# Attention and first in-projection in direct fp32, all their weights resident

## The chip, the cores and the metric

The kernel runs on all eight cores of one Trainium2 chip. The time is device microseconds of the core that ends last. Each core has TensorE (PE, with its own weight loads PEld), VectorE (DVE), ScalarE (ACT), GpSimd (POOL) and SyncE (SP, which here only issues loads and stores); they run side by side and wait for each other by semaphores.

## The reference

Four sequences of 256 tokens with 256 channels go through two layers, each a sum of parallel branches around a Mamba-type mixer and a mixture of experts. Two cores share one sequence. What the change touches is the beginning:

```
xn  = layernorm(x);  hn = rmsnorm(xn) * ln1_w
q = hn @ wq (32 heads of 64);  k, v = hn @ wk, hn @ wv (8 heads)
attn = softmax(causal(q k^T / 8));  h = xn + (attn v) @ wo
proj = xn @ in_proj_w.T          # gate 512, conv 512 + 64 + 64, dt 8
conv = silu(depthwise conv of 4 taps);  dt = softplus(dt + bias)
t = rmsnorm(h);  router: top 2 of 8 experts, then experts of 1024
```

Behind it come the scan of layer 0, the eight experts, and the whole of layer 1 (its own in-projection, scan and 16 experts).

## The kernel before

Three blocks follow each other, with a barrier of all engines between them: `attention_block` (L605, attention and in-projection of layer 0, router, gather of the tokens of each expert), `experts0_block` (L1388, 32 steps of expert weights with the scan woven in), `layer1_block` (L1891). In each block every engine has its own list, written by hand, in the order in which the code stands; nothing is planned at run time. All PSUM is one tensor of eight banks.

**Products.** fp32 values are split into a high and a low part in fp32r, and three matmuls replace one (`product3`, L68). Weights land in a ring of four raw slots; ACT makes the high part (`split_w`, L825), DVE (the first three) or POOL (seven, and two halves of the in-projection weights) the low part (`split_rest`, L682); split weights of queries and outputs live in rings of eight units. The activations are split too: `hn`, `xn`, and each unit's output (`split_o`, L597, on DVE).

**The attention loop.** 16 units u of two heads. On PE a unit is `turn_a` (transposes of probabilities), now and then tiles of the in-projection, `project_q(u+3)`, `project_o(u-2)`, `turn_b`, `scores(u+2)`, `heads_out(u)`. ACT copies outputs (L570) and transposes (L564), makes the exponentials (L556), copies queries (L549), splits weights. DVE copies the second transposes (L595), normalises (L589), takes maxima (L577, L578) and negates and scales them (L580). The second transposes share bank 6 with the outputs; queries have a half of bank 4.

**The in-projection** (`MixerIn`) has ten tiles: dt with C, B, then conv and gate in turn. Tiles 0 to 3 are made within the loop (units 11, 12 and 15), 4 to 7 behind it, 8 and 9 behind the router. ACT takes a conv tile by two instructions (L357, L358), a gate tile by a Silu (L372), and softplus of dt by exponential and logarithm; DVE does the convolution (L449).

**Behind the loop.** DVE sums the residual (L964), normalises (L970), PE turns the rows (L691), the router's scores follow (L151), its maximum is L162; then ranks, slots, one-hot (L252), gather (L1038) in two groups; the second group waits for all four gates. The first expert matmul is L1074.

**Loads.** All from SP, in order: x, the ten weight pieces (from the fifth on when a slot is free), the in-projection weights after the sixth, experts0 weights 3 to 6 of seven slots, then 0 to 2 when the last split is done, the layer-1 in-projection weights (L712, into the place of those of layer 0, when these are split), the out-projection, the decays of dt through DRAM (`mixer.sp`). Four places ahead are loaded for the experts of layer 1 during the last steps of experts0.

Of the kernel before, what the change touches and what calls it, by code (L numbers as in the profile page):

```python
# [255 lines left out]
class MixerIn:  # L256
# [5 lines left out]
    def __init__(self, nc, sb, sem, name, banks, at, w, xn, cw, bias, dcol, mup, conv_outs, gate_s, dt, expo, cp, dt_tile, DT, tiles,  # L262
                 da_dram, own, gate_own, Q, padded):
# [6 lines left out]
        self.padded = padded  # L270
        self.cw_last = sb(name + "_cw_last", [P, nconv])
# [17 lines left out]
    def with_gate(self, n):  # L289

        return n + 1 < len(self.tiles) and self.tiles[n + 1][0] == "gate" and self.at[n + 1][0] == self.at[n][0]
# [8 lines left out]
    def readers(self, n):  # L300

        kind, _, _, i = self.tiles[n]
        same = sum(1 for t in self.tiles[:n + 1] if t[0] == kind)
        out = [] if kind == "dt" else [(self.conv_took if kind == "conv" else self.gate_took, same)]
        return out + ([(self.dt_took, 1)] if i == self.dt_tile and kind != "gate" else [])
# [22 lines left out]
    def pe(self, pe, n):  # L328

        kind, c0, m, i = self.tiles[n]  # L330
        f = slice(c0, c0 + m)
        before = [i for i in range(n) if self.at[i][0] == self.at[n][0] and not (i == n - 1 and self.with_gate(i))
                  and not (kind == self.tiles[i][0] == "gate")]
        if before:

            for semaphore, count in self.readers(before[-1]):
                pe.wait_ge(semaphore, count)
# [11 lines left out]
    def act_take(self, act, j):  # L349
# [5 lines left out]
        act.wait_ge(self.projected, n + self.with_gate(n - 1))  # L355
# [13 lines left out]
    def act_gate(self, act, i):  # L369
        n = self.tile_of("gate", i)  # L370
        act.wait_ge(self.projected, n)
        self.nc.scalar.activation(self.gate_s[:, i], self.bank(n - 1)[:, 0:self.n_gate], ACT.Silu,  # L372
                                  scale=self.mup[0]).then_inc(self.gate_took, 1)

    def act_all_gates(self, act):

        n = self.tile_of("gate", NE1 - 1)
        b, _ = self.at[n - 1]
        act.wait_ge(self.projected, n)
        self.nc.scalar.activation(self.gate_s[:].rearrange("p i t -> p (i t)"), self.banks[:, b], ACT.Silu, scale=self.mup[0]).then_inc(self.gate_took, 1)  # L380

    def act_dt(self, act):
        n = self.tile_of("dt" if self.dt_tile < 0 else "conv", self.dt_tile)
        act.wait_ge(self.projected, n)
# [69 lines left out]
class Attention:  # L454
# [7 lines left out]
    WU = 8  # L462

    def __init__(self, nc, sb, sem, banks, hn, wq, wo, k_t, v_tok, ident, ident_bf, mask_bf):
# [4 lines left out]
        self.mx, self.nb, self.rs, self.ri = (sb(s, [P, 2, 4]) for s in ("mx", "nb", "rs", "ri"))  # L469
        self.o_hi, self.o_lo = sb("o_hi", [P, self.OS, T], F32R), sb("o_lo", [P, self.OS, T], F32R)  # L470
        self.ps_s = banks[:, 0:4].rearrange("p (u h) n -> p u h n", u=2)
        self.ps_q, self.ps_t = banks[:, 4, 0:T], banks[:, 5]

        self.ps_tb, self.ps_o = banks[:, 6, 0:T], banks[:, 6, T:2 * T]
        self.ps_h = banks[:, 7].rearrange("p (t n) -> p t n", t=TT)
        (self.q_made, self.q_taken, self.s_made, self.maxed, self.nb_made, self.exp_made, self.inverted, self.p_made,
         self.ta_made, self.tb_made, self.pta_copied, self.ptb_copied, self.o_made, self.o_his, self.o_los, self.wo_made) = (
            sem(s) for s in ("q_made", "q_taken", "s_made", "maxed", "nb_made", "exp_made", "inverted", "p_made",
                             "ta_made", "tb_made", "pta_copied", "ptb_copied", "o_made", "o_his", "o_los", "wo_made"))
# [4 lines left out]
    def project_q(self, pe, u):  # L484
        nc, (wq_hi, wq_lo), (hn_hi, hn_lo) = self.nc, self.wq, self.hn

        wait_after(pe, self.q_taken, u)
        for k in range(KH):
            c = slice(k * P, (k + 1) * P)
            mm = product3(nc, self.ps_q, wq_hi[:, u % self.WU, c], wq_lo[:, u % self.WU, c], hn_hi[:, k], hn_lo[:, k], k == 0, k == KH - 1)  # L490
        mm.then_inc(self.q_made, 1)

    def project_o(self, pe, u):
        nc, (wo_hi, wo_lo) = self.nc, self.wo
        pe.wait_ge(self.o_los, u + 1)
        for t in range(TT):
            tok = slice(t * P, (t + 1) * P)
            mm = product3(nc, self.ps_h[:, t], self.o_hi[:, u % self.OS, tok], self.o_lo[:, u % self.OS, tok], wo_hi[:, u % self.WU], wo_lo[:, u % self.WU],
                          u == 0 and t == 0, u == self.NU - 1 and t == TT - 1)
        mm.then_inc(self.wo_made, 1)  # L500
# [25 lines left out]
    def turn_b(self, pe, u):  # L526

        wait_after(pe, self.ptb_copied, u)
        wait_after(pe, self.o_los, u)
# [4 lines left out]
    def heads_out(self, pe, u):  # L534
        nc = self.nc
        pe.wait_ge(self.pta_copied, u + 1)
        pe.wait_ge(self.ptb_copied, u + 1)
        for h in range(2):
# [6 lines left out]
    def take_q(self, act, u):  # L545
# [3 lines left out]
        self.nc.scalar.activation(self.q[:, u % self.QS], self.ps_q, ACT.Copy).then_inc(self.q_taken, 1)  # L549

    def exps(self, act, u):
# [3 lines left out]
        for n, (h, src, dst) in enumerate(self.parts):  # L555
            op = self.nc.scalar.activation(self.probs[:, u % 2, dst], self.ps_s[:, u % 2, h, src], ACT.Exp, bias=self.nb[:, u % 2, n:n + 1],  # L556
                                           scale=self.SCALE, accum_out=self.rs[:, u % 2, n:n + 1])
# [8 lines left out]
    def take_o(self, act, u):  # L566
# [3 lines left out]
        self.nc.scalar.activation(self.o_hi[:, u % self.OS], self.ps_o, ACT.Copy).then_inc(self.o_his, 1)  # L570

    def maxima(self, dve, u):
# [4 lines left out]
        nc.vector.reduce_max(self.mx[:, u % 2, 0:2], ps[:, :, 0:T], axis=X)  # L577
        nc.vector.reduce_max(self.mx[:, u % 2, 2:4], ps[:, :, T:T + P], axis=X).then_inc(self.maxed, 1)  # L578
        dve.wait_ge(self.maxed, u + 1)
        nc.vector.tensor_scalar(self.nb[:, u % 2], self.mx[:, u % 2], -self.SCALE, None, ALU.mult).then_inc(self.nb_made, 1)  # L580
# [16 lines left out]
    def split_o(self, dve, u):  # L597
        dve.wait_ge(self.o_his, u + 1)
        self.nc.vector.tensor_tensor(self.o_lo[:, u % self.OS], self.ps_o, self.o_hi[:, u % self.OS].bitcast(F32), ALU.subtract).then_inc(self.o_los, 1)  # L599


EARLY = 4 * Attention.WU * KH * P


def attention_block(nc, new, io, banks, k, early, experts, later):  # L605
# [5 lines left out]
    with ExitStack() as ctx:  # L611
        sb, sem = new(ctx)
        ident, eps = k["ident"], k["eps"][:, 0:1]
        x_res, xn_hi, xn_lo, t_hi, t_lo = (k[s] for s in ("x_res", "xn_hi", "xn_lo", "t_hi", "t_lo"))
        xn, hn, h_tok, t_tok = (sb(s, [P, TT, H]) for s in ("xn", "hn", "h_tok", "t_tok"))
        hn_hi, hn_lo = sb("hn_hi", [P, KH, T], F32R), sb("hn_lo", [P, KH, T], F32R)
        t_t = sb("t_t", [P, KH, T])
        k_t, v_tok = k["kv"][:, 0:KT * T].rearrange("p (m t) -> p m t", m=KT), k["kv"][:, KT * T:].rearrange("p (t n) -> p t n", t=TT)
        ident_bf, mask_bf = sb("ident_bf", [P, P], BF16), sb("mask_bf", [P, T + P], BF16)
        RAW, RW = 4, KH * NKV * D  # L620
        raw = k["raw"][:, 0:RAW * RW].rearrange("p (s n) -> p s n", s=RAW)
        in_raw = k["in_raw"][:, 0:KH * PROJ0].rearrange("p (k n) -> p k n", k=KH)

        shared = sb("shared", [P, 2, max(2 * RW, KH * PROJ0)], F32R)
        wk, wv = (tuple(shared[:, i, n * RW:(n + 1) * RW].rearrange("p (k n) -> p k n", k=KH) for i in range(2)) for n in range(2))
        in0 = tuple(shared[:, i, 0:KH * PROJ0].rearrange("p (k n) -> p k n", k=KH) for i in range(2))

        WQ = Attention.WU * KH * P
        wq, wo = (tuple(early[:, first + i * WQ:first + (i + 1) * WQ].rearrange("p (u n) -> p u n", u=Attention.WU) for i in range(2))
                  for first in (0, EARLY - 2 * WQ))  # L630
        flat = lambda pair: tuple(w.rearrange("p a b -> p (a b)") for w in pair)
        G = Attention.WU // UNITS
        units = lambda pair, g: tuple(w[:, g % G * UNITS:(g % G + 1) * UNITS].rearrange("p a b -> p (a b)") for w in pair)
        of_k = lambda name: io[name].rearrange("(k p) n -> p k n", p=P)
        groups = lambda name, g: io[name][g * UNITS:(g + 1) * UNITS].rearrange("u p n -> p u n")

        order = [("wk", 0), ("wq_tiles", 0), ("wv", 0), ("wq_tiles", 1), ("wo_tiles", 0), ("wq_tiles", 2), ("wo_tiles", 1), ("wq_tiles", 3), ("wo_tiles", 2), ("wo_tiles", 3)]
        shared_by = {"wk": wk, "wv": wv}
        weights = [(of_k(name), flat(shared_by[name])) if name in shared_by else (groups(name, g), units(wq if name == "wq_tiles" else wo, g))
                   for name, g in order]  # L640
        NW = len(weights)
        weights_of = lambda name, g: order.index((name, g))

        split_at = {0: weights_of("wo_tiles", 0), 1: weights_of("wq_tiles", 2), 2: weights_of("wo_tiles", 1), 5: weights_of("wq_tiles", 3),
                    7: weights_of("wo_tiles", 2), 11: weights_of("wo_tiles", 3)}
        IN0_AT = (7, 8)

        DT_AT, B_AT = Attention.NU - 5, Attention.NU - 4
        ON_DVE = 3
        ld = [sem(f"ld{i}") for i in range(RAW)]  # L650
        (ld_x, ld_small, ld_in0, w_his, w_los, w_los_pool, in0_his, in0_los, constants, xn_made, hn_made, x_turned, hn_turned, xn_his, hn_his, xn_los, hn_los,
         k_made, k_took, v_made, v_took, h_made, t_made, t_turned, t_taken, t_his, t_los, added, spread, w_halved) = (sem(s) for s in (
            "ld_x", "ld_small", "ld_in0", "w_his", "w_los", "w_los_pool", "in0_his", "in0_los", "constants", "xn_made", "hn_made", "x_turned", "hn_turned",
# [1642 lines left out]
```

## Time and profile before

| what | us |
|---|---|
| median of 3 runs (lowest, highest) | 327.36 (326.99, 328.14) |
| the profiled execution | 326.89 |
| its span on the slowest core, core 0 | 325.1 |
| span of the eight cores | 320.1 to 325.1 |
| PE busy on core 0 | 274.6 (84%) |
| DVE, ACT, POOL busy on core 0 | 163.9, 141.4, 25.4 |

The span runs from the first to the last instruction of a core; the profiled execution has 1.8 us more around it. Starts are microseconds from the span's beginning. PEclk is the granted clock of TensorE as a share of the full one: 1.00 is 2.4 GHz, 0.50 is 1.2 GHz. A matmul that stands in the program as one instruction can be several in the trace: a direct fp32 one is two, an fp32r one is one. In the timeline, `x4` joins four equal instructions, and the time is from the start of the first to the end of the last, the matmuls overlapping in the pipeline.

### The profile page before, as it was taken

How to read it: one execution, taken by the hardware profiler on the slowest of the kernel's cores; microseconds unless marked ns; L12 is line 12 of the kernel's file. 1: busy time of each engine (PE TensorE's matmuls, PEld its weight loads, DVE VectorE, ACT ScalarE, POOL GpSimd, SP SyncE). 2: the span in 40 equal slices, each digit the busy share in tenths (PEclk: the TensorE clock that was granted, in tenths of full speed). 3: DMA queues.
4: the chain of work that ended last, by engine and by line, in shares of the span. 5: the costliest groups of instructions: out<-in, count | busy, mean ns of one | idle time of the engine just before them, and what ended most of it. 6: DMA issues, size and time to landing. Idle time of an engine off the chain costs nothing. (4 is left out here: it accounts for less than half of the span.)

```text
span 325.1 us, 5169 instructions; the slowest of 8 cores (320.1 to 325.1 us)
## 1 busy us (share of the span) xinstructions
PE 274.6 (84%) x1898; PEld 225.5 (69%) x1898; DVE 163.9 (50%) x412; ACT 141.4 (43%) x360; POOL 25.4 (8%) x23
## 2 busy tenths in 40 slices
PE   0697889979778767899999999999960997999993
PEld 0685677657657664799999897999940674656682
DVE  2746778787665789013351164123324288880231
ACT  1757866866753765222223222022120677522230
POOL 0005222180200000000000000000002000000000
PEclk9999999999997967699999999999995599999999
DMA  7889800000096000156688788672772739200000
GB/s 155 291 220 319 305 21 0 2 0 3 8 293 226 0 3 0 65 175 222 207 274 284 262 253 247 225 255 94 276 277 84 323 69 316 90 0 2 3 0 16
DMA packets 13652, 47.64 MB, mean 147 GB/s; under 512 B 1320, under 2 KB 6712, under 8 KB 12344
## 3 DMA queue, kind: packets, MB, share of 16 engines
q1 hardware_dynamic: 13192, 45.99, 43.0%
q10 hardware_dynamic: 432, 1.28, 1.5%
q8 instruction: 17, 0.28, 0.3%
q14 instruction: 11, 0.09, 0.1%
HBM read 47.10 MB, written 0.17 MB: 145 GB/s over the span
## 5 line engine op out<-in xcount | busy, mean ns | idle before, releaser
L1074 PE MATMUL banks<-t_kv,t_raw 128*128 128x128 f32 x512 | 64.8, 281 | 1.6 <-PEq L2138 1.6
L1074 PEld LDWEIGHTS banks<-t_kv,t_raw 128*128 128x128 f32 x512 | 62.4, 196 | 4.8 <-issue 3.8
L1131 DVE TENSOR_TENSOR t_x_g<-t_x_r,banks 128x256 f32<-128x256 f32 x32 | 13.5, 422 | 68.7 <-ACT t_x_r L1119 68.6
L1119 ACT ACTIVATE t_x_r<-banks 128x256 f32<-128x256 f32 x32 | 12.3, 384 | 72.7 <-PE banks L1074 72.7
L1086 PE MATMUL banks<-t_raw,t_x_g 128*128 128x256 f32 x128 | 33.0, 381 | 0.1
L556 ACT ACTIVATE t_probs<-banks,t_nb 128x256 f32<-128x256 f32 (+1 forms) x64 | 26.0, 423 | 6.6 <-DVE t_nb L580 6.5
L1086 PEld LDWEIGHTS banks<-t_raw,t_x_g 128*128 128x128 f32 x128 | 21.9, 191 | 2.1 <-DVE t_x_g L1131 0.5
L685 POOL TENSOR_TENSOR t_early<-t_raw,t_early 128x1024 fp32r<-128x1024 f32 x7 | 16.7, 2382 | 62.8 <-ACT t_early L827 62.8
L589 DVE TENSOR_SCALAR t_probs<-t_probs,t_ri 128x256 f32<-128x256 f32 (+1 forms) x64 | 18.6, 355 | 0.6
L595 DVE COPY t_pt_b<-banks 128x256 f32<-128x256 f32 x16 | 6.8, 425 | 15.3 <-PE banks L531 15.3
L1835 DVE SCALAR_TENSOR_TENSOR t_x_g<-t_x_r,t_w_router,banks 128x176 f32<-128x176 f32 x16 | 5.6, 392 | 16.3 <-ACT t_x_r L1823 16.3
L556 ACT ACTIVATION_READ_ACCUMULATOR t_probs<-banks,t_nb 128x1 f32 x64 | 13.3, 208 | 0.0
L522 PE MATMUL banks<-t_small,t_probs 128*128 128x128 f32 x32 | 8.9, 303 | 4.8 <-DVE t_probs L589 4.3
L564 ACT ACTIVATE t_pt_a<-banks 128x512 f32<-128x512 f32 x16 | 9.6, 601 | 6.9 <-PE banks L523 6.9
L577 DVE TENSOR_REDUCE t_mx<-banks 128x2 f32<-128x512 f32 x16 | 11.0, 686 | 2.5 <-PE banks L514 2.5
L79 PE MATMUL banks<-t_x_t,t_in_raw 128*128 128x256 f32 (+2 forms) x44 | 11.5, 419 | 0.8 <-ACT t_x_t L2021 0.8
L531 PE MATMUL banks<-t_small,t_probs 128*128 128x128 f32 x32 | 6.3, 279 | 6.7 <-DVE t_o_lo L599 6.7
L541 PE MATMUL banks<-t_pt_a,t_kv 128*64 128x256 f32 x64 | 10.5, 404 | 1.2 <-DVE t_pt_b L595 1.2
L570 ACT ACTIVATE t_o_hi<-banks 128x256 fp32r<-128x256 f32 x16 | 6.2, 388 | 12.0 <-PE banks L542 11.9
L510 PE MATMUL banks<-t_kv,t_q 64*128 64x256 f32 x64 | 11.2, 428 | 0.0
L580 DVE TENSOR_SCALAR t_nb<-t_mx 128x4 f32<-128x4 f32 x16 | 10.7, 670 | 0.5
L70 PE MATMUL banks<-t_hn_hi,t_early 128*128 128x256 f32 x32 | 10.5, 328 | 0.0
(334 smaller groups left out, 595.5 us busy)
## 6 DMA issues: line engine op xcount, KB each, us to landing
t_raw<-in_x_w SPq DMA_DIRECT2D x32, 768.0 KB, 5.1
t_raw<-in_x_w SPq DMA_DIRECT2D x4, 1088.0 KB, 5.7
t_x_raw<-in_x_w SPq DMA_DIRECT2D x4, 1088.0 KB, 10.8
t_raw<-in_wq_tiles SPq DMA_DIRECT2D x4, 512.0 KB, 10.6
t_raw<-in_wo_tiles SPq DMA_DIRECT2D x4, 512.0 KB, 6.7
t_in_raw<-in_in_w SPq DMA_DIRECT2D x1, 1344.0 KB, 14.6
t_in_raw<-in_in_w SPq DMA_DIRECT2D x1, 1160.0 KB, 10.9
t_s_delta<-in_delta SPq DMA_DIRECT2D x1, 1024.0 KB, 6.8
```

Of the source, the lines that this page charges most:

```text
L70: nc.tensor.matmul(out, w_hi, x_hi, start=start, stop=False)
L79: return nc.tensor.matmul(out, w[0], x[0], start=start, stop=stop)
L510: nc.tensor.matmul(ps[:, h, 0:T], q[rows[h], P:T], self.k_t[rows[h], m, :], start=True, stop=False)
L556: op = self.nc.scalar.activation(self.probs[:, u % 2, dst], self.ps_s[:, u % 2, h, src], ACT.Exp, bias=self.nb[:, u % 2, n:n + 1], scale=s ...
L577: nc.vector.reduce_max(self.mx[:, u % 2, 0:2], ps[:, :, 0:T], axis=X)
L580: nc.vector.tensor_scalar(self.nb[:, u % 2], self.mx[:, u % 2], -self.SCALE, None, ALU.mult).then_inc(self.nb_made, 1)
L589: op = nc.vector.tensor_scalar(p, p, self.ri[:, u % 2, n:n + 1], None, ALU.mult)
L685: engine.tensor_tensor(lo, raw[:, n % RAW], hi.bitcast(F32), ALU.subtract).then_inc(done, 1)
L1074: mm = self.nc.tensor.matmul(self.ps_uv[s % 2][:, (i * JS0 + j) * CAP:(i * JS0 + j + 1) * CAP], raw[:, first:first + P], self.buf["x"][:, ...
L1086: mm = self.nc.tensor.matmul(self.ps_ye[e % 2][:, 0:H], b["g"][:, s % 2, j * CAP:(j + 1) * CAP], self.raw(s)[:, UV0 + j * H:UV0 + (j + 1) ...
L1119: self.nc.scalar.activation(self.buf["r"][:, s % 2], self.ps_uv[s % 2][:, 0:JS0 * CAP], ACT.Relu).then_inc(self.relued, 1)
L1131: self.nc.vector.tensor_tensor(self.buf["g"][:, s % 2], self.buf["r"][:, s % 2], self.ps_uv[s % 2][:, JS0 * CAP:], ALU.mult).then_inc(self ...
```

## The change

- Queries, keys, values, output projection and the first in-projection are plain fp32 matmuls on unsplit weights and activations; the splits on ACT, DVE and POOL go.
- The ten weight pieces have places of their own; SP issues all loads at once without a wait: x, ten pieces, in-projection weights, ten (before seven) slots of experts0, the out-projection. The layer-1 in-projection weights are issued when all ten tiles are made, ahead of the decays.
- The loop's order on PE: `turn_a`, `turn_b`, `project_o(u-2)`, `project_q(u+3)`, `scores(u+2)`, `heads_out(u)`. Second transposes share bank 4 with the queries, so `turn_b` waits for the copy of q and `project_q` for the copy of the transposes. The scale goes to the copy of q; the maximum is negated as it is taken.
- In-projection tiles, now C with dt, B, four conv, four gate, in pairs of a bank: 0 and 1 in the last unit ahead of `heads_out`, 2 and 3 behind output 14, 4 and 5 behind output 15, 6 and 7 behind the turned rows and ahead of the router, 8 and 9 behind it. All of ACT's and DVE's part of them stands behind the loop; the convolution of tile 1 goes behind the router's weights.
- The gather's second group no longer waits for the gates; gates are made two at a time, behind the copies of the gathered tokens.
- Seven places, not four, are loaded ahead for layer 1's experts, and there SP issues the out-projection and the rest of the experts ahead of the decays.

The core of the diff:

```diff
     def project_q(self, pe, u):
...
         wait_after(pe, self.q_taken, u)
+
+        wait_after(pe, self.ptb_copied, u - 2)
         for k in range(KH):
-            mm = product3(nc, self.ps_q, wq_hi[:, u % self.WU, c], wq_lo[:, u % self.WU, c], hn_hi[:, k], hn_lo[:, k], k == 0, k == KH - 1)
+            mm = nc.tensor.matmul(self.ps_q, self.wq(u)[:, k * P:(k + 1) * P], self.hn[:, k], start=k == 0, stop=k == KH - 1)
...
     def turn_b(self, pe, u):
 
         wait_after(pe, self.ptb_copied, u)
-        wait_after(pe, self.o_los, u)
+        pe.wait_ge(self.q_taken, min(u + 3, self.NU))
...
@@ attention_block, SP
-            sp.wait_ge(in0_los, KH)
+            for n, (name, g) in enumerate(order):
+                dram = dram_of(name, g)
+                sp.dma_start(weights[:, n].rearrange("p (a n) -> p a n", n=dram.shape[2]), dram).then_inc(ld[n], 16)
+            sp.dma_start(in_raw, io["in0_w"].rearrange("(k p) n -> p k n", p=P)).then_inc(ld_in0, 16)
+            later(sp)
+            sp.dma_start(k["w_out0"][:], io["out0_w"].rearrange("(k p) n -> p k n", p=P)).then_inc(k["ld_out0"], 16)
+
+            sp.wait_ge(mixer.projected, NT)
             sp.dma_start(k["in_raw"].rearrange("p (k n) -> p k n", k=KH), io["in1_w"].rearrange("(k p) n -> p k n", p=P)).then_inc(k["ld_in1"], 16)
...
@@ attention_block, PE
                 a.turn_a(pe, u)
+                a.turn_b(pe, u)
+                if u >= 2:
+                    if (u - 2) % UNITS == 0:
+                        loaded(pe, "wo_tiles", (u - 2) // UNITS)
+                    a.project_o(pe, u - 2)
                 if u + 3 < a.NU:
...
                     a.project_q(pe, u + 3)
...
                 if u + 2 < a.NU:
                     a.scores(pe, u + 2)
+                if u == a.NU - 1:
+
+                    pe.wait_ge(ld_in0, 16)
+                    pe.wait_ge(a.exp_made, a.NU)
+                    mixer.pe(pe, 0)
+                    mixer.pe(pe, 1)
                 a.heads_out(pe, u)
             a.project_o(pe, a.NU - 2)
+            for n in range(2, 4):
+                mixer.pe(pe, n)
             a.project_o(pe, a.NU - 1)
 
-            pe.wait_ge(a.exp_made, a.NU)
-            pe.wait_ge(a.pta_copied, a.NU)
-            for n in range(4, 8):
+            for n in range(4, 6):
                 mixer.pe(pe, n)
+            pe.wait_ge(mixer.conv_took, 2)
+            pe.wait_ge(mixer.dt_took, 1)
             pe.wait_ge(t_made, 1)
             turn_rows(pe, banks[:, 0], t_tok).then_inc(t_turned, 1)
+            for n in range(6, 8):
+                mixer.pe(pe, n)
             pe.wait_ge(t_taken, 1)
             router.pe(pe)
...
             pe.wait_ge(mixer.conv_took, len(conv_outs))
-            pe.wait_ge(mixer.gate_took, NE0)
             experts.pe_gather(pe, 1)
+
+            pe.wait_ge(mixer.gate_took, 2)
...
@@ attention_block, ACT
             a.take_o(act, a.NU - 1)
+            mixer.act_dt(act)
+            mixer.act_take(act, 0)
+            mixer.act_dt_exp(act)
+            mixer.act_take(act, 1)
             mixer.act_dt_log(act)
             mixer.act_take(act, 2)
             norm_h.act(act)
...
@@ attention_block, DVE
-            a.split_o(dve, a.NU - 1)
-            mixer.dve_convolve(dve, 1)
+            mixer.dve_dt(dve)
+            mixer.dve_convolve(dve, 0)
+            mixer.dve_dt_sum(dve)
             dve.wait_ge(a.wo_made, a.NU)
             nc.vector.tensor_tensor(h_tok[:], a.ps_h, xn[:], ALU.add).then_inc(h_made, 1)
...
+            mixer.dve_convolve(dve, 1)
             mixer.dve_convolve(dve, *mixer.turns[2])
...
@@ Experts0, Experts1, layer1_block
-    RAW = 7
+    RAW = 10
...
-    PLACES = (5 * W0 + 896, 4 * W0 + 256, 0, W1)
+    PLACES = (2 * W1, 3 * W1, 4 * W1, 5 * W1, 6 * W1, 0, W1)
...
             sp.dma_start(scan.delta[:], io["delta1"]).then_inc(scan.delta_loaded, 16)
-            experts.sp(sp, range(experts.AHEAD, experts.AHEAD + 2))
+            end.sp(sp)
+            experts.sp(sp, range(experts.AHEAD, experts.NS))
             mixer.sp(sp)
             scan.load_decays(sp)
-            end.sp(sp)
-            experts.sp(sp, range(experts.AHEAD + 2, experts.NS))
```

## Rows read from the trace of the kernel before

**Rows 1.** Cores: span of each, mean granted clock of TensorE

```profile
core 0: 325.1 us, clock 0.945
...
core 7: 323.8 us, clock 0.960
```

**Rows 2.** Windows of core 0: stretch, its length, busy us (instructions), clock, DMA

```profile
24.80:101.60 76.80, 64.64 (x521) 48.50 (x519) 55.93 (x152) 54.35 (x180) 22.03 (x9) 1.00 0.37 118
101.60:117.10 15.50, 12.57 (x81) 11.47 (x82) 10.12 (x26) 9.18 (x15) 0.00 (x0) 0.84 0.07 24
117.10:132.10 15.00, 9.35 (x34) 6.90 (x34) 11.84 (x38) 7.19 (x17) 0.28 (x2) 0.61 0.01 2
132.10:240.20 108.10, 108.00 (x782) 100.21 (x782) 33.27 (x68) 23.85 (x55) 0.00 (x0) 0.98 0.67 224
```

**Rows 3.** Windows of core 2, tail and experts, the same columns

```profile
100.90:114.20 13.30, 10.37 (x82) 9.27 (x83) 10.05 (x27) 9.10 (x15) 0.00 (x0) 1.00 0.10 30
114.20:130.10 15.90, 9.62 (x34) 7.04 (x33) 11.81 (x39) 7.25 (x18) 0.27 (x2) 0.68 0.00 1
130.10:236.20 106.10, 106.04 (x782) 98.35 (x782) 33.27 (x68) 23.82 (x55) 0.00 (x0) 1.00 0.76 229
```

**Rows 4.** Timeline of PE, one unit: start, us, engine, line, operation, tiles

```profile
50.45 0.33 PE L522 MATMUL banks<-t_small,t_probs 128*128 128x128 f32 x1
...
50.86 0.37 PE L70 MATMUL banks<-t_hn_hi,t_early 128*128 128x256 f32 x1
...
52.38 0.38 PE L531 MATMUL banks<-t_small,t_probs 128*128 128x128 f32 x2
52.69 0.70 PE L510 MATMUL banks<-t_kv,t_q 64*128 64x256 f32 x4
...
54.78 0.33 PE L522 MATMUL banks<-t_small,t_probs 128*128 128x128 f32 x1
```

**Rows 5.** Groups by line in the loop of core 0: count, busy us, mean ns

```profile
L685 POOL TENSOR_TENSOR t_early<-t_raw,t_early 128x1024 fp32r<-128x1024 f32 x7 | 16.7, 2382 | 62.8 <-ACT t_early L827 62.8
...
L827 ACT ACTIVATE t_early<-t_raw 128x1024 fp32r<-128x1024 f32 x7 | 7.6, 1080 | 0.0
```

**Rows 6.** Timeline of core 0, late units (bracket: idle before, and releaser)

```profile
83.67 3.10 DVE L589 TENSOR_SCALAR t_probs<-t_probs,t_ri 128x256 f32<-128x256 f32 x4
...
97.38 0.33 PE L522 MATMUL banks<-t_small,t_probs 128*128 128x128 f32 x1 [0.44 <-DVE t_probs L589]
```

**Rows 7.** Timeline of PE, direct fp32 at the higher and at the lower clock

```profile
151.69 1.03 PE L1086 MATMUL banks<-t_raw,t_x_g 128*128 128x256 f32 x4
...
253.36 5.63 PE L79 MATMUL banks<-t_x_t,t_in_raw 128*64 128x256 f32 x12 [0.78 <-ACT t_x_t L2021]
```

**Rows 8.** Timeline of PE at the first keys

```profile
12.76 0.55 PE L744 MATMUL banks<-t_hn_hi,t_shared 128*128 128x256 f32 x1 [1.85 <-DVE t_shared L685]
```

**Rows 9.** Timeline of PE on core 7, the first turn of unit 0

```profile
25.93 0.27 PE L522 MATMUL banks<-t_small,t_probs 128*128 128x128 f32 x1
```

**Rows 10.** Timeline of core 2 behind the loop

```profile
105.82 1.28 ACT L393 ACT_TABLE_LOAD   x1
...
106.17 1.49 DVE L449 SCALAR_TENSOR_TENSOR t_b_dt<-t_m_padded,t_small,t_b_dt 64x256 f32<-64x256 f32 x3
...
107.11 0.41 ACT L393 ACTIVATE t_m_dt_l<-t_m_dt_u 8x256 f32<-8x256 f32 x1
...
107.55 0.39 ACT L357 ACTIVATE t_m_padded<-banks 128x256 f32<-128x256 f32 x1
107.59 0.68 DVE L964 TENSOR_TENSOR t_h_tok<-banks,t_xn 128x512 f32<-128x512 f32 x1
...
107.95 0.56 ACT L358 ACTIVATE t_conv_x<-banks,t_small,t_m_cw_last 128x256 f32<-128x256 f32 x1
...
111.73 0.66 PE L691 MATMUL banks<-t_small,t_t_tok 128*128 128x128 f32 x4 [1.61 <-DVE t_t_tok L970]
```

**Rows 11.** DMA issue of the layer-1 input weights: KB, us to landing

```profile
t_in_raw<-in_in_w SPq DMA_DIRECT2D x1, 1344.0 KB, 14.6
```

More of the change, by code:

```diff
@@ L287, in bank, with made @@
         return self.banks[:, b, first:first + (self.n_gate if self.tiles[n][0] == "gate" else T)]
-    def with_gate(self, n):
-        return n + 1 < len(self.tiles) and self.tiles[n + 1][0] == "gate" and self.at[n + 1][0] == self.at[n][0]
+    def made(self, n):
+        return self.group[n][-1] + 1
     def by_chunk(self, ap):
@@ L302, in readers @@
         kind, _, _, i = self.tiles[n]
-        same = sum(1 for t in self.tiles[:n + 1] if t[0] == kind)
-        out = [] if kind == "dt" else [(self.conv_took if kind == "conv" else self.gate_took, same)]
-        return out + ([(self.dt_took, 1)] if i == self.dt_tile and kind != "gate" else [])
+        if kind == "gate":
+            gates = [group for group in dict.fromkeys(self.group.values()) if self.tiles[group[0]][0] == "gate"]
+            return [(self.gate_took, gates.index(self.group[n]) + 1)]
+        out = [(self.conv_took, sum(1 for t in self.tiles[:n + 1] if t[0] == "conv"))] if kind == "conv" else []
+        return out + ([(self.dt_took, 1)] if i == self.dt_tile else [])
     def sp(self, sp):
@@ L331, in pe @@
         f = slice(c0, c0 + m)
-        before = [i for i in range(n) if self.at[i][0] == self.at[n][0] and not (i == n - 1 and self.with_gate(i))
-                  and not (kind == self.tiles[i][0] == "gate")]
+        before = [i for i in range(self.group[n][0]) if self.at[i][0] == self.at[n][0]]
         if before:
-            for semaphore, count in self.readers(before[-1]):
-                pe.wait_ge(semaphore, count)
+            for i in self.group[before[-1]]:
+                for semaphore, count in self.readers(i):
+                    pe.wait_ge(semaphore, count)
         tok = self.gate_own if kind == "gate" else slice(0, T)
@@ L595, in take_pt_b, with attention_block @@
         self.nc.vector.tensor_copy(self.pt_b[:, u % 2].rearrange("p h q -> p (h q)"), self.ps_tb).then_inc(self.ptb_copied, 1)
[L597 to L605, printed above, removed]
+def attention_block(nc, new, io, banks, k, experts, later):
     UNITS = 4
@@ L625, in attention_block @@
[L625 to L631, printed above, removed]
@@ L639, in attention_block @@
-        weights = [(of_k(name), flat(shared_by[name])) if name in shared_by else (groups(name, g), units(wq if name == "wq_tiles" else wo, g))
-                   for name, g in order]
-        NW = len(weights)
+        NW = len(order)
+        weights = sb("weights", [P, NW, RW])
         weights_of = lambda name, g: order.index((name, g))
-        split_at = {0: weights_of("wo_tiles", 0), 1: weights_of("wq_tiles", 2), 2: weights_of("wo_tiles", 1), 5: weights_of("wq_tiles", 3),
-                    7: weights_of("wo_tiles", 2), 11: weights_of("wo_tiles", 3)}
@@ L646, in attention_block @@
[L646 to L651, printed above, removed]
+        chunk = lambda name, g, n: weights[:, weights_of(name, g)].rearrange("p (a n) -> p a n", n=n)
+        wk, wv = chunk("wk", 0, NKV * D), chunk("wv", 0, NKV * D)
+        wq = lambda u: chunk("wq_tiles", u // UNITS, KH * P)[:, u % UNITS]
@@ L673, in attention_block, with loaded @@
         block = ctx.enter_context(nc.Block())
[L675 to L685 removed]
+        def loaded(eng, name, g):
+            eng.wait_ge(ld[weights_of(name, g)], 16)
         def turn_rows(pe, bank, src):
```

222 lines of the change are left out of this document (63 added, 159 removed).

## The prediction, made before the changed kernel was run

> **What bounds the kernel now.** I read the cores first, then the stages of the slowest one, then the order of time inside the stage that the change touches. The eight cores do the same work; core 0 ends last with the lowest mean clock [rows 1]. On it the attention loop, from the first turn of unit 0 to that of unit 15, is 76.8 us with TensorE (PE) busy for 64.64, so some 12 us of it are gaps; from there to the router's maximum 15.5, from there to the first expert 15.0, then 108.1 of experts in which PE is never idle [rows 2]. Core 2 needs 13.3, 15.9 and 106.1 for the last three [rows 3]: the same instructions, with the clock at 1.00 where core 0 shows 0.84 and 0.98. So the loop and the tail behind it are open to this change; experts0 and layer 1 read the same weights and run the same matmuls, and only their clock at the start and their loads can differ.
>
> Inside the loop, a unit without any weight split is packed: first turn 0.41, the two projections together 1.52, second turn 0.31, scores and heads 2.09, in all 4.33 [rows 4]. The mean over 15 units is 76.8/15 = 5.12. The extra comes with the splits: seven of 1.08 on ScalarE (ACT) ahead of the exponentials, and seven of 2.38 on GpSimd (POOL) [rows 5]; beside a POOL one the normalisation of four pieces took 3.10 on VectorE (DVE) [rows 6], and the next turn waits for that. In-projection tiles in units 11, 12 and 15 lengthen it too.
>
> **Part by part.**
>
> Head. Keys started at 12.76 after 1.85 of waiting for a weight split [rows 8]. With direct fp32 that split is gone and keys wait for the turned input only: I take 11.9. Then fp32 instructions. Four of 256 columns took 1.03 at the higher clock, 0.22 apart; twelve took 5.63 at the lower, 0.47 apart or a little less [rows 7]. One product over 256 channels is two chunks of two instructions, so four, where three products in fp32r made six at half the price. In order: keys 0, eight at 0.43, to 15.4; q0, partly at the lower clock, to 17.0; keys 1, eight at 0.22, to 18.7; scores 0 and q1, 1.7, to 20.4; values, eight of 512 columns at 0.43, to 23.9; scores 1 and q2 to about 26.2. Loop start was 24.8 [rows 2]: **+1.4**. Bounds: 0 if the missing ACT and DVE work lets keys start earlier still, +3 if the lower clock lasts to the values.
>
> Loop. Splits, the rounding of the output's remainder on DVE and the negated maximum go; all loads are out at the start into tiles of their own, so no ring is waited for. PE per unit becomes 0.41 + 0.31 + 8 x 0.22 = 1.74 for both projections + 2.09, and 0.1 for one more change between steps: **4.65**, against 4.33 in an undisturbed unit. Direct fp32 thus costs PE 0.3 a unit and takes away the gaps. Where a projection or the scores are missing, the chain turn, copy, exponentials, normalisation decides; unit 14, without q, in-projection or scores, took 101.59 - 97.38 = 4.2 [rows 2, 6]. Sum: units 0 and 1 at 4.2, eleven at 4.65, unit 13 at 4.25, unit 14 at 4.2 = 68.0 against 76.8: **-8.8**. Bounds: 15 x 4.33 = 65 (projections hidden in waits) and 15 x 4.9 = 73.5, if the new wait bites: project_q and the second turn now share a bank, so q waits for DVE's copy of the second turn with only project_o (0.87) between, and scores, heads and the next turn are queued behind it on PE. DVE is idle when the second turn ends, so I count the copy as covered.
>
> Tail up to the router. What the loop gives is partly taken back here, as eight of ten in-projection tiles stand behind the last unit's scores. From the first turn of unit 15, PE does 0.41 + 0.31 + 0.87 (o 13) + 1.74 (tiles 0, 1) + 0.8 (heads) = 4.1; o 14, tiles 2 and 3, o 15 bring it to 7.7, and the residual sum on DVE starts at 8.2. On core 2 it started 6.7 behind that turn [rows 3, 10]. ACT is later still: after its copy of the last heads at 4.75 come three small ones of 0.41, three tile takes of 0.56 with a copy of about 0.4 ahead of each, two table loads of 1.28 and the root 0.3 [rows 10], together 7.0, so the root ends at 11.75. Add 1.15 for reciprocal and scaling and PE turns the rows at 12.9, where core 2 had 10.8 [rows 3, 10]. Tiles 6 and 7 stand ahead of the router: 0.65 + 1.74 + 1.1 gives 16.4 at the higher clock, and 19.1 if all of that runs at the lower. PE has waited some 3 us before it, and core 0's tail shows 0.84 [rows 2], so I take **17.8**, against 15.5 before.
>
> Loads of tables in a row weigh here. The table load at 105.82 was followed by its function 1.29 later [rows 10], nothing between. The Trainium skill, "ScalarE: Activation LUTs", What ACT_TABLE_LOAD costs, prices a switch at 2.66 us, load and drain; by it the two switches would cost 2.8 more than I count (an estimate from that page). That would be 328.6; the row shows no drain behind a load, so it gets no chance of its own, and the sum follows the row.
>
> Router to experts. The convolution of 1.49 [rows 10] that DVE did before the residual moves behind the router weights; the gathers lose their wait for the gates. With both ends, 15.0 (all hidden, core 0) and 15.9 + 1.5 = 17.4 (none hidden, core 2) [rows 2, 3], I take **16.7**, as DVE has no gap there to hide it.
>
> Sum for core 0: 26.2 + 68.0 + 17.8 + 16.7 = 128.7 for the first expert, before 132.1: **-3.4**.
>
> Clock into the experts. Core 0 entered them at the lower level and took 108.1, core 2 at the higher and took 106.1: 2.0 [rows 2, 3]. With the gates no longer waited for, PE ends its gathers some 5 us before the experts start, so I expect every core to start them at the lower level. The price is 0 to 3.5 (7 us at half speed); core 0 already pays 2.0, and the slowest of eight I put at 2.7: **+0.7**. The Trainium skill, "TensorE: Matmul & The Clock Gate", Part 1, calls the throttled level the default that activity lifts; by that all eight would pay here, and the two cores shown have gone one way each.
>
> Which core ends last. Core 0's lead in lateness came from its clock in the tail; with all of them there, the late starter decides: core 7 began the loop at 25.93, core 0 at 24.8 [rows 2, 9]: **+1.1**.
>
> Loads. Ten expert slots instead of seven fill while the loop runs, and experts0 had no PE idle: 0, bounds 0 to +0.5. The last stage's earlier prefetch of seven experts: its start waits for no load in this trace, 0, bounds -1 to 0. The layer-1 input weights are now loaded only when the last tile is done, ahead of the decay store on SP: counted as hidden; a rival below.
>
> Total: -3.4 + 0.7 + 1.1 = -1.6 on the profiled 326.89, so 325.3. The median of the runs shown is 327.36, 0.47 above the profiled one: **325.8**.
>
> **Rivals.**
>
> Clock kept. If PE's tiles and gathers hold the higher level through the tail, the router comes at 16.4 (-1.4) and the experts cost 2.7 less: 325.8 - 4.1 = 321.7. For it: core 2 did so in the stretch to the router. Against: longer waits of PE than core 2 had.
>
> Lower clock throughout, the slower side. From the wait for the normalised rows on, PE stays at the lower level until 7 us into the experts: router at 19.1 (+1.3), experts 1.4 more, residual sum 0.4 more as tiles 2 to 5 run slow: 328.9. It decides once the drop comes before tiles 6 and 7 on the core that starts late. For it: core 0's tail; against: seven of eight cores ended earlier than core 0.
>
> SP queue. Layer-1 weights, 1344 KB, took 14.6 to land behind other loads [rows 11]. Issued about 3.6 after the router, with the decay store and the barrier (3.7) behind them, they end 21.9 after it against 16.7: +5.2, 331. It decides once they take over 9.4; for it the row, against: the queue is empty by then.
>
> Longer loop. The bank wait costs 0.25 in each of eleven units, +2.8: 328.6. For it: the copy is bare of slack by a few tenths; against: DVE lost three operations per unit.
>
> **How the numbers follow.** Forecast 54% (its own range 324.0 to 327.5), clock kept 15%, lower clock 17%, SP queue 6%, longer loop 8%. 0.3%, about what a measurement here tells from no change, is 1 us: faster is below 326.4, slower above 328.3. Of the forecast's 54, 35 lie below 326.4, 16 between and 3 above; clock kept is all faster (15), and some 2 of the rest; the lower clock and the longer loop are split between no change (10) and slower (13), the queue is slower (6). That is 0.52, 0.26, 0.22. The range from 322.2 to 329.4 leaves out the queue and the outer parts of the clock cases.
>
> **What would show it.** Loop start near 26.2, unit starts 4.65 apart with PE idle nowhere else; ACT's Sqrt load ending after the residual sum is ready; the router's maximum 16 to 19 behind the last unit's turn; gathers done before the last convolution; the first experts at the lower level on most cores. The forecast is wrong if units come below 4.4 or above 4.9, if the clock holds through the tail, or if SP's decay loads end the stage.

## The result: a third of a per cent slower, and where it went

The changed kernel takes 328.27 us (median of 20 runs, 327.45 to 329.12); the kernel before, run beside it on the same chip, 327.17. The ratio is 1.0036, 95% interval 1.0025 to 1.0047. Forecast were 325.8 us, a ratio of 0.995. So it lost 1.1 us where 1.6 were to be won. Medians are over all runs; ratios and intervals leave out the runs in which one die showed a lower granted clock than the other and took longer.

The profiled execution took 328.91, and its slowest core is core 3, which also began the loop last. Its stages, cut at the same events as [rows 2] and [rows 3] (start of the loop, first turn of unit 15, router's maximum, first expert, last down product of the experts, end); the columns are stretch, length, busy time of each engine with its instructions, clock, DMA:

```profile
27.70:96.40 68.70, 65.47 (x455) 45.77 (x453) 37.82 (x121) 43.06 (x165) 0.00 (x0) 1.00 0.39 130
96.40:114.60 18.20, 14.65 (x71) 11.98 (x71) 8.57 (x22) 11.80 (x21) 0.00 (x0) 0.89 0.01 1
114.60:131.30 16.70, 9.02 (x30) 6.72 (x30) 13.16 (x41) 7.17 (x15) 0.36 (x2) 0.70 0.23 83
131.30:239.10 107.80, 107.73 (x782) 99.97 (x782) 33.25 (x68) 23.82 (x55) 0.00 (x0) 0.98 0.69 223
239.10:326.70 87.60, 66.11 (x404) 46.23 (x403) 40.81 (x94) 34.59 (x69) 2.43 (x6) 0.90 0.22 71
```

The loop went from 76.8 [rows 2] to 68.7, and TensorE is busy for 65.5 of that: its gaps shrank from 12.2 us to 3.2. The tail to the router grew from 15.5 on core 0, 13.3 on core 2 [rows 2, 3], to 18.2. All of this is close to the forecast. The row that is not is the last one. Core 0 had 325.1 - 240.2 = 84.9 for the rest in the kernel before [rows 1, 2]; it is 87.6 now, and on core 0 of the changed kernel it is 88.0:

```profile
128.30:236.50 108.20, 108.11 (x782) 100.33 (x782) 33.25 (x68) 23.88 (x55) 0.00 (x0) 0.98 0.74 222
236.50:324.50 88.00, 66.26 (x403) 46.38 (x403) 40.81 (x94) 34.63 (x69) 2.44 (x6) 0.90 0.24 71
```

PE does the same work there, 66.0 us before and 66.3 now. What lies between is the seam of two blocks. Core 0 of the changed kernel, timeline of all engines from the last down product on (start, length, engine, line, operation; in brackets the idle time before it and who ended it):

```profile
236.50 0.80 SPq L2079 DMA_DIRECT2D t_raw<-in_x_w  x2
...
238.06 0.28 PE L1005 MATMUL banks<-t_x_ys_lo,t_x_ot 128*128 128x256 f32 x1
...
239.82 0.69 DVE L1405 TENSOR_TENSOR t_x_res<-banks,t_x_res 128x512 f32<-128x512 f32 x1
247.01 0.33 SPq L1856 DMA_DIRECT2D t_s_delta<-in_delta  x1
...
247.07 0.15 DVE L399 TENSOR_SCALAR t_m_acol<-t_small 64x1 f32<-64x1 f32 x1 [6.56 <-PEq L2045]
```

PE's last matmul is over at 238.3, DVE's last sum at 240.5, and nothing runs until 247.0. The bracket names PE's own queue. What it does is seen in the view by source line; the columns are minimum, median and maximum in ns, then first and last start. First the kernel before, core 0, then the changed one, core 0:

```profile
L1452 PEldq COMPARE_BRANCH  x1: 3901/3901/3901, 242.2 to 242.2; - x1
```

```profile
L1359 PEldq COMPARE_BRANCH  x1: 6947/6947/6947, 238.5 to 238.5; - x1
```

It is the branch around the code for lists longer than an expert's slots, the last thing in PE's list before the barrier. On the eight cores it took 3.7 to 4.8 us before and 6.1 to 7.3 now. ACT and DVE have the same branch in their lists, and it takes them 0.05 and 0.08 us in both kernels; ACT's in the changed one:

```profile
L1391 ACTq COMPARE_BRANCH  x1: 50/50/50, 237.4 to 237.4; - x1
```

Behind the barrier, core 0 needs 77.5 to the end in both kernels. So the last stage itself is unchanged, and the loss stands in one branch. The first row of the timeline is the suspect: two prefetches for layer 1's experts, issued 0.03 and 0.40 us behind the end of the last down product. The kernel before issued its last one 1.2 us ahead of that end, 0.8 ahead of that product's start.

### The profile page after: what moved, and what is told of

Read it like the earlier page. It is cut to its first block and busy times, and to the rows that moved or that the text cites. A ratio compares the mean times of both kernels' runs of the same rounds, so it can differ in the third digit from the quotient of the medians.

```text
span 326.7 us, 4918 instructions; the slowest of 8 cores (322.0 to 326.7 us)
## 1 busy us (share of the span) xinstructions
PE 279.9 (86%) x1802; PEld 222.8 (68%) x1802; DVE 140.5 (43%) x374; ACT 129.6 (40%) x346; POOL 3.4 (1%) x14
## 5 line engine op out<-in xcount | busy, mean ns | idle before, releaser
L487 PE MATMUL banks<-t_hn_t,t_weights 128*128 128x256 f32 x64 | 17.5, 397 | 1.2 <-DVE t_pt_b L590 1.2
L495 PE MATMUL banks<-t_weights,t_o 128*128 128x256 f32 x64 | 16.6, 381 | 0.0
L584 DVE TENSOR_SCALAR t_probs<-t_probs,t_ri 128x256 f32<-128x256 f32 (+1 forms) x64 | 16.1, 316 | 0.6
L574 DVE TENSOR_REDUCE t_nb<-banks 128x2 f32<-128x512 f32 x16 | 11.0, 686 | 11.5 <-PE banks L510 11.5
L567 ACT ACTIVATE t_o<-banks 128x256 f32<-128x256 f32 x16 | 6.2, 387 | 24.4 <-PE banks L539 24.4
L487 PEld LDWEIGHTS banks<-t_hn_t,t_weights 128*128 128x128 f32 x64 | 11.8, 198 | 4.2 <-issue 1.6
L580 DVE RECIPROCAL t_ri<-t_rs 128x4 f32<-128x4 f32 x16 | 2.8, 178 | 25.6 <-ACT t_probs L553 25.6
L1742 DVE SCALAR_TENSOR_TENSOR t_x_g<-t_x_r,t_w_router,banks 128x176 f32<-128x176 f32 x16 | 5.6, 391 | 16.3 <-ACT t_x_r L1730 16.3
L79 PE MATMUL banks<-t_xn_t,t_in_raw 128*128 128x256 f32 (+2 forms) x40 | 12.3, 460 | 0.0
L1877 PE MATMUL banks<-t_small,t_shared 128*128 128x128 f32 x4 | 1.1, 434 | 12.5 <-DVE t_shared L1980 12.5
L495 PEld LDWEIGHTS banks<-t_weights,t_o 128*128 128x128 f32 x64 | 11.0, 190 | 1.0 <-issue 0.2
```

What stands on the lines that cost most here:

```text
L79: return nc.tensor.matmul(out, w[0], x[0], start=start, stop=stop)
L487: mm = nc.tensor.matmul(self.ps_q, self.wq(u)[:, k * P:(k + 1) * P], self.hn[:, k], start=k == 0, stop=k == KH - 1)
L495: mm = nc.tensor.matmul(self.ps_h[:, t], self.o[:, u % self.OS, tok], self.wo(u), start=u == 0 and t == 0, stop=u == self.NU - 1 and t == ...
L574: nc.vector.reduce_max(self.nb[:, u % 2, 0:2], ps[:, :, 0:T], axis=X, negate=True)
L584: op = nc.vector.tensor_scalar(p, p, self.ri[:, u % 2, n:n + 1], None, ALU.mult)
```

## The experiments

Two theories were to be told apart first. **Instruction load**: the branch jumps to code that has to be fetched, and the fetch waits behind the prefetches in the DMA engines. **Place of the code**: the branch costs more because the program is another one. The other runs test the tail and the clock.

**e1, the two late prefetches moved to the start of the last stage.**

```diff
-            for s, last in enumerate((24, 25, 27, 28, 29, 31, 31)):
+            for s, last in enumerate((24, 25, 27, 28, 29)):
...
             end.sp(sp)
-            experts.sp(sp, range(experts.AHEAD, experts.NS))
+            experts.sp(sp, range(5, experts.NS))
```

> The changed kernel, but its last two prefetches of layer-1 experts, which wait for the last down product of experts0, are issued at the start of the last stage. Theory (instruction load behind the prefetch): PE's branch at the end of experts0, 6.1 to 7.0 us in the changed kernel and 3.9 to 4.8 before, falls to 4 or less, the time from the last down product to the end goes from 88.0 to 85.4 or less, ratio to the kernel before about 0.996. Rival (the branch costs more because of where its code lies): branch still 6 to 7, ratio 1.004.

Measured: 324.39 us, ratio 0.9931 (0.9905 to 0.9957). The branch takes 3.4 to 3.9 on the eight cores, and the time from the last down product to the end 84.2 to 84.6 (85.9 to 88.0 in the changed kernel). Core 0, the branch and the DMA queues' traffic from 236 to 244 us (the columns are packets, MB, share of 16 engines):

```profile
L1359 PEldq COMPARE_BRANCH  x1: 3456/3456/3456, 239.3 to 239.3; - x1
```

```profile
q1 hardware_dynamic: 24, 0.07, 2.2%
q8 instruction: 2, 0.03, 1.6%
q14 instruction: 2, 0.02, 0.8%
```

With two prefetches, core 0 of the changed kernel, from 236 to 246 us:

```profile
q1 hardware_dynamic: 287, 2.23, 72.9%
q8 instruction: 1, 0.02, 1.0%
q14 instruction: 2, 0.02, 0.5%
```

Some kilobytes of instructions stand beside 2.2 MB of weights on the same 16 engines. Everything else of the change is in e1, and it is 1.0% faster than the changed kernel: those two issues cost 3.4 us of it, and decide the sign of the whole.

**e2, the same fault put into the kernel before.**

```diff
-            for s, last in enumerate((27, 27, 29, 30)):
+            for s, last in enumerate((27, 27, 31, 31)):
```

> The kernel before, with the last two of its four prefetches of layer-1 experts held until the last down product of experts0, as in the changed kernel. Theory (instruction load behind the prefetch): PE's branch grows from 3.9 to 4.8 us to 6 to 7, ratio 1.007. Rival (place of the code): branch as before, ratio 1.000.

Measured: 330.14 us, 1.0097 (1.0064 to 1.0130); the branch takes 6.5 to 7.8 on the eight cores. Core 0:

```profile
L1452 PEldq COMPARE_BRANCH  x1: 6641/6641/6641, 237.5 to 237.5; - x1
```

The code is that of the kernel before, instruction for instruction but for a wait's count, so the place of the code is out as a reason.

**e7, the kernel before with no prefetch in flight at that point.**

```diff
-            for s, last in enumerate((27, 27, 29, 30)):
+            for s, last in enumerate((27, 27, 29)):
...
-            experts.sp(sp, range(experts.AHEAD, experts.AHEAD + 2))
+            experts.sp(sp, range(3, experts.AHEAD + 2))
```

> The kernel before, with the last of its four prefetches (issued 0.8 us ahead of the last down product) moved to the start of the last stage, so that none is in flight at the end of experts0. Theory (instruction load behind the prefetch): branch from 3.7 to 4.8 us down to 3.4 to 3.9 as in e1, last down product to end 84.8 instead of 85.4: ratio 0.998. Rival (one prefetch is hidden anyway): branch and time as before, 1.000.

Measured: 327.01 us, 0.9968 (0.9948 to 0.9988); branch 3.4 to 3.9, last down product to end 84.5 to 84.8 (84.0 to 85.2 in the kernel before). The kernel before had been paying this wait too, in a smaller size.

**e10 and e8, one and three late prefetches in the changed kernel.**

```diff
-            for s, last in enumerate((24, 25, 27, 28, 29, 31, 31)):
+            for s, last in enumerate((24, 25, 27, 28, 29, 31)):
...
-            experts.sp(sp, range(experts.AHEAD, experts.NS))
+            experts.sp(sp, range(6, experts.NS))
```

```diff
-            for s, last in enumerate((24, 25, 27, 28, 29, 31, 31)):
+            for s, last in enumerate((24, 25, 27, 28, 31, 31, 31)):
```

> The changed kernel with one, not two, prefetches held until the last down product; the other is issued at the start of the last stage. Theory (the instruction load waits for the bytes queued): branch half way between 3.6 us of e1 and 6.8 of the changed kernel, 5.2 or less. Rival (a price for any transfer that is in flight when the branch is reached, whatever is queued behind it, as three prefetches showed with 7.3): 6.5 or more.

> The changed kernel with three, not two, prefetches held until the last down product. Theory (the instruction load waits behind all bytes queued): branch one transfer longer, 9 to 10 us instead of 6.1 to 7.3, ratio 1.012. Rival (a fixed price as soon as any transfer is in flight): branch 6 to 7, ratio 1.004.

Measured, one: 326.68 us, 0.9982 (0.9950 to 1.0014), branch 4.9 to 6.1. Three: 329.28 us, 1.0029 (1.0008 to 1.0049), branch 6.4 to 8.7. Core 0 of each:

```profile
L1359 PEldq COMPARE_BRANCH  x1: 5287/5287/5287, 238.1 to 238.1; - x1
```

```profile
L1359 PEldq COMPARE_BRANCH  x1: 7756/7756/7756, 239.8 to 239.8; - x1
```

The means over the cores are 3.6, 5.4, 6.8 and 7.3 us for none, one, two and three. Neither the wait for all bytes (9 to 10 expected for three) nor a fixed price (6.5 or more expected for one) describes this: each of the first two loads lengthens the wait. Of the third that cannot be said: other traces with two late loads have means of 7.0 to 7.3 (e2, e3, e4), and e8 is no slower than the changed kernel.

The traces also show what the branch waits for. On all eight cores of all twelve traces exactly one packet of 16 KB (0.02 MB in the view) on the instruction queue q8 starts while PE is in the branch. The branch ends 1.3 to 1.6 us behind the end of that packet, in 94 of the 96 branches (0.8 and 1.2 in the other two); this fixed distance is the tie between them, as no run took the fetch itself away. What differs is when the packet starts: in the mean 1.1 us into the branch in e1, 2.9 with one late load, 4.3 in the changed kernel, 4.8 with three. Core 0 of e1, from 240.25 to 240.50 us (the branch runs from 239.3 to 242.8), then core 0 of the changed kernel, from 243.00 to 243.25 (the branch runs from 238.5 to 245.4):

```profile
q8 instruction: 1, 0.02, 25.2%
```

```profile
q8 instruction: 1, 0.02, 40.0%
```

So the 3.2 us between e1 and the changed kernel are the later start of one fetch of instructions. The Trainium skill, "DMA: Bandwidth & Descriptors", Queues, rings and completion order, says that an engine takes its queues in turn, a packet of each; by that a fetch would wait for packets in hand, not for all that is queued. The trace agrees where two or three loads are late: 29 to 106 packets of weights start between the fetch and the end of the branch, in the changed kernel and e8. With one late load, e10, there are at most 4, so the fetch started when the load was all but through. A packet of weights takes 0.33 us at the median, so the added wait is as long as several of them; what sets its length is open.

**e4, e5: the clock at the start of the experts.** Both add unread fp32 matmuls behind the second gather, e4 eight to the changed kernel, e5 five to e1.

```diff
             experts.pe_gather(pe, 1)
+            for _ in range(8):
+                nc.tensor.matmul(banks[:, 7], ident, wv[:, 0], start=True, stop=True)
```

> The changed kernel, with eight matmuls of 512 columns in fp32 added behind the second gather, whose results nobody reads; they fill some 7 of the 7.5 us that PE waits ahead of the experts. Theory (the lower clock in the first experts comes from that wait): experts 105.9 us instead of 107.3 to 107.8 on every core, ratio 0.998 to 0.999. Rival (the level there does not follow from what PE did just before): experts 107.5, ratio 1.004, or above if the added work delays the barrier.

> The kernel of e1 with five matmuls of 512 columns behind the second gather, whose results nobody reads (some 4.3 us at the higher clock, where eight delayed the experts). Theory (the clock follows PE's wait, the delay came from the fill's length): experts 105.9 us on every core, first expert at most 16.0 behind the router's maximum, 1.6 less than e1: ratio 0.988. Rival (the two or three microseconds left between fill and experts are enough for the lower level): experts 107.5, ratio 0.993.

Measured, e4: 327.90 us, 1.0025 (1.0008 to 1.0041). The experts take 106.2 in the window of core 0, and the same on all eight cores, but they begin 18.2 behind the router's maximum on six of them: on these the clock had fallen during the gathers, the fill began later and held the barrier. On core 0 a gain of 2.0 and a loss of 2.4 meet. The clock came as the theory had it and the delay as the rival allowed: the fill was too long. Core 0, router to experts and experts:

```profile
112.50:130.70 18.20, 14.45 (x45) 8.55 (x45) 13.13 (x41) 7.17 (x15) 0.36 (x2) 0.91 0.28 76
130.70:236.90 106.20, 106.13 (x782) 98.39 (x782) 33.23 (x68) 23.86 (x55) 0.00 (x0) 1.00 0.70 226
```

Measured, e5: 325.64 us, 0.9921 (0.9894 to 0.9948), which cannot be told from e1. Four cores begin the experts at the higher level, four do not. Core 1 waited 1.7 us behind its fill and kept the level, core 0 waited 3.3 and lost it; first core 0, then core 1, wait and experts:

```profile
124.80:128.10 3.30, 0.01 (x1) 0.02 (x1) 1.33 (x4) 1.24 (x4) 0.00 (x0) 1.00 0.00 0
128.10:236.00 107.90, 107.81 (x782) 100.03 (x782) 33.26 (x68) 23.82 (x55) 0.00 (x0) 0.98 0.73 223
```

```profile
128.10:129.80 1.70, 0.02 (x1) 0.05 (x1) 0.00 (x0) 0.15 (x1) 0.00 (x0) 1.00 0.00 0
129.80:236.00 106.20, 106.14 (x782) 98.36 (x782) 33.25 (x68) 23.92 (x55) 0.00 (x0) 1.00 0.76 226
```

**e3, e6: the router ahead of the tiles.** e3 changes the order in the changed kernel alone; e6 has it with e1's loads, e5's fill, and the first two lines added below, three unread matmuls in PE's wait for the normalised rows, which e3 lacks.

```diff
+            for _ in range(3):
+                nc.tensor.matmul(banks[:, 1], ident, wv[:, 0], start=True, stop=True)
             pe.wait_ge(t_made, 1)
             turn_rows(pe, banks[:, 0], t_tok).then_inc(t_turned, 1)
-            for n in range(6, 8):
-                mixer.pe(pe, n)
             pe.wait_ge(t_taken, 1)
             router.pe(pe)
-            for n in range(8, NT):
+            for n in range(6, 8):
                 mixer.pe(pe, n)
             slots.pe(pe)
+            for n in range(8, NT):
+                mixer.pe(pe, n)
```

> The changed kernel, with in-projection tiles 6 and 7 behind the router and 8 and 9 behind the slots. Theory (the router waits for the tiles on PE, and DVE's chain sets the rest): router's maximum 16.0 us behind the last unit's first turn instead of 18.1, first expert 2 us earlier on every core, ratio 0.997 to 0.998. Rival (the first expert is held by the gathers or by ACT): first expert at most 0.5 earlier, ratio 1.003.

> The kernel of e5, with tiles 6 and 7 behind the router and 8 and 9 behind the slots, and three unread matmuls in PE's wait of 3.5 us for the normalised rows. Theory (the router pays the tiles ahead of it and the lower clock after that wait): clock 1.00 through router and tiles, router's maximum 15.4 behind the last unit's first turn instead of 18.1, first expert at most 16.0 behind it: 2.6 less than e5, ratio 0.980. Rival (the clock falls in spite of the fill): router's maximum 16.5 and the slots late by one, ratio 0.985.

Measured, e3: 328.01 us, 1.0028 (1.0008 to 1.0048). The router's maximum comes 16.5 to 16.9 behind the turn (18.1 before this edit, 16.0 expected), but the first expert only 0.1 to 0.5 earlier, counted from that turn, on seven cores, and 1.5 on core 3. Here is why, core 0 of e3: PE at the lower clock needs 3.76 for the two tiles, and DVE waits for the slots that stand behind them.

```profile
111.68 3.76 PE L79 MATMUL banks<-t_xn_t,t_in_raw 128*128 128x256 f32 x8
115.24 0.21 PE L226 MATMUL banks<-t_sl_m,t_sl_before 128*128 128x8 bf16 x1
```

```profile
115.66 0.17 DVE L237 SCALAR_TENSOR_TENSOR t_place<-banks,t_sl_m 128x16 f32<-128x16 f32 x1 [1.08 <-PE banks L230]
```

Measured, e6: 322.27 us, 0.9837 (0.9814 to 0.9860). With the clock held through PE's wait the router's maximum comes at 15.7 on every core and the experts 15.8 to 16.3 behind it. On seven of the eight cores the experts began at the lower level, behind a wait of 2.9 to 3.3 us after the fill; the eighth waited 2.6 and kept the higher level.

**e9, the same with seven unread matmuls behind the gather.**

```diff
-            for _ in range(5):
+            for _ in range(7):
```

> The kernel of e6 with seven, not five, unread matmuls behind the second gather, so that PE waits 1.5 us ahead of the experts where it waited 3.3 in e6 on the cores that fell to the lower clock, and 2.6 on the one that did not. Theory: experts 105.9 us on nearly all cores, first expert not over 0.3 later: ratio 0.979 to 0.980. Rival (the fill delays the barrier as in e4): first expert a microsecond later, ratio 0.984.

Measured: 319.90 us, 0.9775 (0.9734 to 0.9815), the fastest of all: 2.2% under the kernel before. Slowest core, from the turn of unit 15 to the experts' end and on to the kernel's end:

```profile
96.10:111.90 15.80, 14.04 (x69) 10.20 (x70) 8.49 (x23) 11.76 (x21) 0.00 (x0) 1.00 0.01 2
111.90:127.70 15.80, 13.63 (x52) 8.40 (x51) 13.13 (x42) 7.26 (x16) 0.36 (x2) 1.00 0.24 88
127.70:233.90 106.20, 106.14 (x782) 98.37 (x782) 33.24 (x68) 23.91 (x55) 0.00 (x0) 1.00 0.71 226
233.90:317.60 83.70, 64.99 (x404) 45.40 (x403) 40.80 (x94) 34.67 (x69) 2.44 (x6) 0.90 0.25 75
```

On this core the clock is at 1.00 from the loop to the end of the experts, where the changed kernel had 0.89, 0.70 and 0.98; the experts take 106.2 on all eight. Matmuls that nobody reads do this; real work in those waits was not tried.

## Why the prediction was wrong

Its steps one by one, forecast against core 0 of the changed kernel, and core 3 where it differs:

| step | forecast | core 0 | core 3 |
|---|---|---|---|
| start of the loop | 26.2 | 25.7 | 27.7 |
| loop | 68.0 | 68.7 | 68.7 |
| to the router's maximum | 17.8 | 18.1 | 18.2 |
| to the first expert | 16.7 | 15.8 | 16.7 |
| experts | 108.1 + 0.7 = 108.8 | 108.2 | 107.8 |
| last down product to the end | as before, 84.9 | 88.0 | 87.6 |

On the late starter the forecast put the start at 26.2 + 1.1 = 27.3. So core 3 is 0.4, 0.7 and 0.4 late in the first three stages and 1.0 early in the experts, and these nearly cancel, which is luck; the last row, 2.7, is left and makes most of the miss of 3.2 on the span.

**Head, right in the mean.** The eight cores start the loop 1.5 us later in the mean, 26.0 against 24.5; forecast +1.4. On core 0 it is 0.9: its keys begin at 10.8, where 11.9 was counted, and need 14.9 from there to the loop, where 14.3 was counted.

**Loop, right.** The unit below takes 4.63 on core 0, forecast 4.65; the output and query projections have four instructions each, 1.03 long:

```profile
53.57 0.33 PE L518 MATMUL banks<-t_small,t_probs 128*128 128x128 f32 x1
...
54.29 1.03 PE L495 MATMUL banks<-t_weights,t_o 128*128 128x256 f32 x4
55.15 1.03 PE L487 MATMUL banks<-t_hn_t,t_weights 128*128 128x256 f32 x4
56.11 0.70 PE L506 MATMUL banks<-t_kv,t_q 64*128 64x256 f32 x4
...
58.20 0.33 PE L518 MATMUL banks<-t_small,t_probs 128*128 128x128 f32 x1
```

No wait of the new bank order is left open in it: the longer-loop rival did not occur.

**Tail, right, with ACT as the engine that sets it.** On core 0 the root ends at 106.34, 11.96 behind the turn (forecast 11.75), the rows are turned 13.2 behind it (12.9), and the two tiles stand in front of the router, most of their time at the lower clock (0.57 from 108.06 to 111.03), 3.18 where the pair before them took 1.89:

```profile
104.74 1.28 ACT L124 ACT_TABLE_LOAD   x1
106.04 0.30 ACT L124 ACTIVATE t_nh_std<-t_nh_ms,t_small 128x2 f32<-128x2 f32 x1
```

```profile
107.59 0.63 PE L652 MATMUL banks<-t_small,t_t_tok 128*128 128x128 f32 x4 [3.52 <-DVE t_t_tok L876]
108.06 3.18 PE L79 MATMUL banks<-t_xn_t,t_in_raw 128*128 128x256 f32 x8
```

The function starts 1.30 behind its table load, no drain between, so the sum was right to go by [rows 10] against the 2.66 of the Trainium skill, "ScalarE: Activation LUTs", What ACT_TABLE_LOAD costs.

**Clock and last core, right in kind, price too high.** Every core started the experts at the lower level, and the core that started the loop last ended last. The price was 1.7 in the windows, 107.8 on core 3 against 106.1 on core 2 before [rows 3]; the forecast had 2.7 for the slowest. Against the 108.1 of core 0 before, the term of +0.7 came out at -0.3. e4 and e9 take the price away by filling PE's wait ahead of the experts, so its cause is shown. The clock-kept rival did not occur in the changed kernel; e9 shows its clock, by unread matmuls.

**SP queue, no.** The layer-1 weights landed in 5.7 us with nothing ahead of them, 14.6 before [rows 11]; the gathers and convolutions were longer.

**Lower clock throughout, the slower rival.** Its 328.9 is near the result, but not by its mechanism: the router came at 18.2 behind the turn, not at 19.1 (which is itself 0.8 short of doubling the 3.49 that it counts), the experts cost 1.7 and not 2.7 + 1.4, and with the clock left as it is e1 ends at 324.4. That the time fell near it, and near the 328.6 of the longer loop, is chance.

**The step that failed** stands in the part on loads: "The last stage's earlier prefetch of seven experts: its start waits for no load in this trace, 0, bounds -1 to 0." The question asked was who waits for these loads. Nobody does; but they pass through the DMA engines while PE's instructions behind the branch have to come, and the fetch started 4.3 us into the branch instead of 1.7 in the kernel before (means of eight cores). The term, put at 0, is +2.7 us on the slowest core in the table above. By the ratios of e1 and the changed kernel the two late issues cost 3.4, of which the kernel before had paid 1.0 already (e7). The bounds, -1 to 0, left no room for a loss, although the branch of 3.9 us stood in the trace of before, with a prefetch in flight.

The rest of the change did about what was forecast. e1 is at 0.9931, and the 0.995 of the forecast lies within its interval; but e1 also drops what the kernel before paid at the branch. Like with like, e1 against e7, neither with a load in flight at the branch, the ratio is 0.9931 / 0.9968 = 0.9963, some 1.2 us won where 1.6 were forecast; the intervals of the two do not tell these apart.

## What to carry to other kernels

A transfer that nobody waits for is not free: ask what else uses the DMA engines while it is in flight, and read the seams between blocks, where an engine jumps and its code has to come by the same engines. Issue prefetches so that they land ahead of a seam or start behind it. When an engine gets faster or loses a wait, look at what its longer idle stretch does to its clock in the work that follows.

## What the runs showed of the hardware

A branch of PE at the end of a block took 3.3 to 3.9 us with the DMA engines nearly empty (e1, e5, e6, e7, e9), and up to 8.7 with three and 9.0 with two transfers of 1088 KB issued 2 us or less ahead of it (e8; e4, core 4). It ended 1.3 to 1.6 us behind one packet of 16 KB on an instruction queue, in 94 of 96 branches; the same branch took ACT 0.05 us. The Trainium skill, "Advanced Engine Details and Errata", ISA Cache, gives cache lines of 16 KB, 256 instructions; that one packet is of that size.

In one program, e5, core 1 began the experts at the higher level of TensorE's clock behind a wait of 1.7 us and core 0 at the lower one behind 3.3; in the rows of e4, e5 and the changed kernel the lower level costs the experts 1.6 to 2.0 us (106.2 against 107.8 to 108.2).
